# Two cross-attention layers on one core: work moved in the first blocks and in the drain

## The edit

`hold_clock` multiplies a matrix of constants and throws the product away; it stands at the start (17), before `mean_x` of the first step (5) and in the third step (9, and 3 after each of three groups of maxima). The norm of layer 0 for the last block is computed while the block before is in layer 1's attention, with other buffers. In the drain the maximum of layer 1 is subtracted by a product with `select` instead of rows of `qs` written by DMA. `folds_1` moves from the second step's layer-0 maxima to its layer-1 maxima, `weights_q1_lo` from the second step to the first, `wq0` is loaded first, and the first key loads are issued by ScalarE. The sums for layer 0's deviation and the mean of layer 1 swap their PSUM banks.

```diff
+        last_n0, last_sq = x_raw[:, 0], x_raw[:, 1]
+        def deviation_bank(l, tail):
+            return psA[:, 0, :] if tail and l == 0 else psF[:, 1, :]
+        def normalised(l, tail):
+            return last_n0 if tail and l == 0 else n[l][:]
...
 # SyncE
+            load("wq0", raw_wq0[:], chunked(wqT0))
             load_tile(Tile(0, 0))
-            load("wq0", raw_wq0[:], chunked(wqT0))
...
             store_keys(0)
-            stack_keys(0, Tile(0, 0))
...
-                if ty is not None:
+                if tx is not None and ty is not None:
                     spread_maximum(ty)
...
 # TensorE
+            def hold_clock(out, n):
+                for _ in range(n):
+                    pe.matmul(out[:, 0:P], f(ones[:]), f(ones[:]), start=True, stop=True)
...
+            pe.wait_ge(ones_set, 1)
+            hold_clock(psS[:, 0, :], 17)
             pe.wait_ge(loaded["wk0"], 16)
...
             def turn_max(l, t, tx, ty):
-                if l == 0 and ty is not None:
-                    wait(pe, dev_step[0], ty.count(2, 1))
-                elif l == 0:
+                if l == 0 and ty is None:
...
+                if tail:
+                    pe.matmul(out, ks[l][0:Q_MAX, p, :], qs[0:Q_MAX, p // PPC, p % PPC, :], start=True, stop=False)
+                    if p == 0:
+                        wait(pe, nm_ready[1], t.count(1, 1))
+                    last = pe.matmul(out, select[0:H, p, :], nmx[0:H, :], start=False, stop=True)
+                else:
+                    last = pe.matmul(out, ks[l][:, p, :], qs[:, p // PPC, p % PPC, :], ...)
...
 # attention: last block's sum of squares, in the attention of the block before it
+                if l == 1 and tx is not None and tn is None:
+                    wait(pe, sq_ready[0], tx.count(1, 1))
+                    for m in range(KC):
+                        last = pe.matmul(deviation_bank(0, True), f(ones[:]), last_sq[:, m, :], start=m == 0, stop=m == KC - 1)
+                    last.then_inc(var_ready[0], 1)
...
 # TensorE, drain_step
-                    w2(to, 0, 0, FG // 2, ty, tv)
-                    wait(pe, sqsum_ready[0], ty.count(1, 1))
-                    wait(pe, att_ready[1], tv.count(KC, KC))
-                    statistic(psF[:, 0, :], sqsum[:], var_ready[0])
-                    w2(to, 0, FG // 2, FG, ty, tv)
-                    wait(pe, zsum_ready, tv.count(1, 1))
-                    statistic(psF[:, 1, :], zsum[:], mean_ready)
-                    w2(to, 1, 0, FG - SUB, ty, tv)
+                    w2(to, 0, 0, FG, ty, tv)
+                    w2(to, 1, 0, 2, ty, tv)
                     for m in range(KC):
                         q1(ty, m, None)
-                    wait(pe, sqsum_ready[1], tv.count(1, 1))
-                    statistic(psF[:, 1, :], zsum[:], var_ready[1])
+                    wait(pe, att_ready[1], tv.count(KC, KC))
+                    wait(pe, zsum_ready, tv.count(1, 1))
+                    statistic(psF[:, 0, :], zsum[:], mean_ready)
                     for i in range(SUB):
+                        if i == SUB - 1:
+                            wait(pe, sqsum_ready[1], tv.count(1, 1))
+                            statistic(psF[:, 1, :], zsum[:], var_ready[1])
                         scores_max(1, ty, i)
-                        w2(to, 1, FG - SUB + i, FG - SUB + i + 1, ty, tv)
+                        w2(to, 1, 2 + i, 3 + i, ty, tv)
                     turn_max(1, ty, None, ty)
+                    w2(to, 1, 2 + SUB, FG, ty, tv)
                     attention(1, ty, None, None, ty, tv, to)
...
 # TensorE, step
+                if third:
+                    wait(pe, pr_ready[1], tv.count(PAIRS, PAIRS))
+                    hold_clock(psS[:, 0, :], 9)
...
                     if tv is not None:
-                        wait(pe, att_ready[1], tv.count(KC, KC))
-                    statistic(psF[:, 0, :], sqsum[:], var_ready[0])
+                        wait(pe, refined[1], tv.count(2 * KC, 2 * KC - 1))
+                    statistic(psF[:, 1, :], sqsum[:], var_ready[0])
...
                     scores_max(0, tx, i)
+                    if third and i < SUB - 1:
+                        wait(pe, q_lo_ready[0], tx.count(KC, KC))
+                        hold_clock(psA[:, 0, :], 3)
...
                     if first and i < SUB - 1:
-                        context_values(raw_wv0, 1 + i)
+                        context_values(raw_wv0, i)
...
-                if second:
-                    folds_1(0, FG // 2)
                 turn_max(0, tx, tx, ty)
-                if second:
-                    folds_1(FG // 2, FG)
+                if first:
+                    context_values(raw_wv0, B - 1)
...
+                    if second and i < SUB - 1:      # after scores_max(1, ty, i)
+                        folds_1(*((0, FG - 2), (FG - 2, FG - 1), (FG - 1, FG))[i])
...
+                if first:
+                    hold_clock(psS[:, 1, :], 5)
                 mean_x(tx, ty)
...
 # ScalarE
             queries(0, Tile(0, 0))
+            act.wait_ge(kt_stored[0], 16 * 2 * KC)
+            for to, src in key_rows(0, 0):
+                act.dma_start(to, src).then_inc(ks_loaded[0], 16)
...
+                    if p == PPC + 1 and tn is None:
+                        wait(act, c0_copied, tx.count(KC, KC))
+                        act.activation(last_sq, c0[:], ACT.Square).then_inc(sq_ready[0], 1)
...
+                if tn is None:
+                    deviation(0, tx, True)
+                else:
...
 # DVE, end of a step
-                    for c in range(KC):
-                        normalise(1, ty, (c,))
-                        residual_1(ty, (c,))
+                    normalise(1, ty, (0,))
+                    residual_1(ty, (0,))
+                    if tn is None:
+                        inverse_deviation(0, tx, True)
+                        normal(0, tx, True)
+                    normalise(1, ty, (1,))
+                    if tn is None:
+                        normal_lo(0, tx, True)
+                    residual_1(ty, (1,))
```

More of the change, by code:

```diff
@@ L310, in run_steps, with key_rows @@
                 peeled(t)
+        last_n0, last_sq = x_raw[:, 0], x_raw[:, 1]
[3 more added lines that the diff above has]
+            return last_n0 if tail and l == 0 else n[l][:]
         def w2_bank(ty):
             return psA if ty is None else psP
+        def key_rows(l, b):
+            for row, table in ((Q_HI, kt_dram[l][0]), (Q_LO, kt_dram[l][0]), (Q_AGAIN, kt_dram[l][1])):
+                for i in range(2):
+                    r = row + DH * i
+                    src = table[b, :, :] if isinstance(b, int) else table[bass.ds(b, 1), :, :].rearrange("b d s -> (b d) s")
+                    src = src.rearrange("(q i d) s -> i d q s", i=2, d=DH)[i]
+                    yield f(ks[l][r:r + DH, :, i * KEYS:(i + 1) * KEYS]), src
         block = ctx.enter_context(nc.Block())
@@ L372, in stack_keys @@
                 wait_alone(sp, sync_passed, (kt_stored[l], 16 * 2 * KC), (st_ready[l], t.count(PAIRS, 0)))
[L373 to L379, removed]
+                for to, src in key_rows(l, t.batch()):
+                    sp.dma_start(to, src).then_inc(ks_loaded[l], 16)
             def store_tile(t):
@@ L513, in folds_1 @@
                     pe.wait_ge(loaded["w1"], 16)
-                    pe.wait_ge(v2_ready, 2)
+                    pe.wait_ge(att_ready[0], KC + 1)
                 for g in range(g0, g1):
@@ L584, in turn_max @@
                 wait(pe, mx_ready[l], t.count(SUB * KC, SUB * KC))
-                if l == 0 and ty is not None:
-                    wait(pe, dev_step[0], ty.count(2, 1))
-                elif l == 0:
+                if l == 0 and ty is None:
                     pe.wait_ge(kt_lo_ready, KC)
-                elif tx is not None:
+                elif l == 1 and tx is not None:
                     wait(pe, att_ready[0], tx.count(KC, KC))
@@ L594, in turn_max, with scores_pair @@
                 last.then_inc(mt_ready[l], 1)
-            def scores_pair(l, t, p):
+            def scores_pair(l, t, p, tail=False):
                 if p == 0:
@@ L601, in scores_pair @@
                         wait(pe, ks_loaded[l], 16 * N_KEYS * t.batch() + 16 * N_KEYS)
-                    if l == 1:
+                    if l == 1 and not tail:
                         wait(pe, nmx_loaded, t.count(32, 32))
@@ L606, in scores_pair @@
                 out = psS[:, p % 2, :]
-                last = pe.matmul(out, ks[l][:, p, :], qs[:, p // PPC, p % PPC, :], start=True, stop=l == 1 and t.half > 0)
+                if tail:
[4 more added lines that the diff above has]
+                else:
+                    last = pe.matmul(out, ks[l][:, p, :], qs[:, p // PPC, p % PPC, :], start=True, stop=l == 1 and t.half > 0)
                 if l == 0:
@@ L611, in scores_pair @@
                     last = pe.matmul(out, select[:, p, :], nm0[:], start=False, stop=True)
-                elif t.half == 0:
```

(123 more changed lines are left out.)

16 lines of the change are left out of this document (4 added, 12 removed).

## The computation

```python
# x (4, 1024, 256), ctx (4, 64, 256); 16 heads of 16; float32
q = split_heads(x @ Wq0.T + bq0); k = split_heads(ctx @ Wk0.T + bk0); v = split_heads(ctx @ Wv0.T + bv0)
a = softmax(where(mask, -inf, q @ k.T * 0.25)) @ v
x = layernorm(x + merge(a) @ Wo.T + bo) * g0 + be0
q = split_heads(x @ Wq1.T + bq1); k, v = the same of ctx with Wk1, Wv1
a = softmax(where(causal, q @ k.T / 4, -1e9)) @ v          # query i sees keys 0..i of 64
y = layernorm(merge(a) + x) * g1 + be1
out = gelu(y @ W1.T + b1) @ W2.T + b2 + y                  # 256 -> 1024 -> 256
```

## The kernel as it stood

| | |
|---|---|
| time, median of 3 | 543.67 us (543.02 to 543.82) |
| profiled execution | 543.34 us, span 541.5 us |
| TensorE (PE) busy | 493.3 us, 91% |
| DVE / ScalarE (ACT) / GpSimd (POOL) busy | 332.6 / 301.3 / 204.9 us |
| chain that ended last | PE 77%, DVE 8%, ACT 5%, SyncE's DMA issues 4%, DMA 3% |

### Its profile

One profiled execution on the slowest core, in us unless ns is written; L12 is line 12 of the kernel. 1 busy time (PEld: TensorE's weight loads), 2 busy tenths in 40 slices (PEclk: granted clock), 3 DMA queues, 4 the chain that ended last, 5 costly groups with the idle time before them and its releaser, 6 DMA issues.

```text
span 541.5 us, 6964 instructions
## 1 busy us (share of the span) xinstructions
PE 493.3 (91%) x2228; PEld 328.8 (61%) x2228; DVE 332.6 (61%) x461; ACT 301.3 (56%) x459; POOL 204.9 (38%) x161
## 2 busy tenths in 40 slices
PE   3889896967999999999999999999999998859997
PEld 2637553623585768665757576666666675525776
DVE  4626866377556876488649774877487747743311
ACT  2146252433786378626872687358835873346680
POOL 6203230241085307640663156513633253004652
PEclk9988877786999999999999999999999999978999
DMA  7681605041131624061507150615041500320011
GB/s 242 145 262 40 156 18 129 6 109 48 45 75 31 163 57 98 1 157 41 119 1 168 43 131 2 143 53 116 2 112 59 117 4 0 89 70 0 1 39 41
DMA packets 36543, 42.43 MB, mean 78 GB/s; under 512 B 15650, under 2 KB 19364, under 8 KB 36516
## 3 DMA queue, kind: packets, MB, share of 16 engines
q1 hardware_dynamic: 35684, 41.30, 30.1%
q10 hardware_dynamic: 832, 0.80, 0.5%
HBM read 11.41 MB, written 5.24 MB: 31 GB/s over the span
## 4 chain that ended last, share of the span: by engine, by line
PE 77%; DVE 8%; ACT 5%; SPq 4%; DMA 3%; issue 2%; POOL 0%; DVEq 0%; ACTq 0%
PE psP L456 9%; PE psP L457 8%; PE psP L458 8%; PE psS L607 7%; PE psS L578 5%; PE psA L463 4%; PE psA L465 4%; PE psA L464 4%; PE psF L711 4%; PE psF L623 3%; PE psS L611 3%; PE psP L623 3%; PE psF L626 3%; PE psP L626 3%; PE psS L580 2%
## 5 line engine op out<-in xcount | busy, mean ns | idle before, releaser
L1427 POOL TENSOR_TENSOR h_lo<-h_f,h_hi 128x512 fp32r<-128x512 f32 x64 | 86.3, 1363 | 174.9 <-ACT h_hi L932 174.7
L951 ACT ACTIVATE probs<-psS 128x512 f32<-128x512 f32 x128 | 70.1, 593 | 48.0 <-PE psS L611 20.3
L1183 DVE TENSOR_REDUCE mx<-psS 128x8 f32<-128x512 f32 x128 | 82.6, 684 | 22.9 <-PE psS L580 11.6
L578 PE MATMUL psS<-kb_hi,q_hi 128*128 128x512 f32 x128 | 57.4, 479 | 8.5 <-DVE mx L1183 7.0
L607 PE MATMUL psS<-qs,ks 128*128 128x512 f32 x128 | 57.5, 470 | 8.3 <-DMA qs<-nmx 4.6
L456 PE MATMUL psP<-n_hi,w_hi 128*128 128x512 f32 x128 | 52.1, 407 | 1.1 <-DVE n_lo L1223 0.6
L926 ACT ACTIVATE h_f<-psP,b1f 128x512 f32<-128x512 f32 x64 | 43.9, 686 | 12.7 <-PE psP L458 8.9
L457 PE MATMUL psP<-n_lo,w_hi 128*128 128x512 f32 x128 | 50.1, 392 | 0.0
L458 PE MATMUL psP<-n_hi,w_lo 128*128 128x512 f32 x128 | 50.0, 390 | 0.0
L607 PEld LDWEIGHTS psS<-qs,ks 128*128 128x128 f32 x128 | 26.2, 206 | 34.1 <-issue 13.6
L456 PE MATMUL psP<-h_hi,w_hi 128*128 128x512 f32 x96 | 41.6, 434 | 0.0
(11 more groups left out here) (152 smaller groups left out, 1035.5 us busy)
## 6 DMA issues: line engine op xcount, KB each, us to landing
qs<-q_hi SPq DMA_DIRECT2D x128, 128.0 KB, 2.3
qs<-q_lo SPq DMA_DIRECT2D x64, 128.0 KB, 2.3
x_raw<-in_xT SPq DMA_DIRECT2D x8, 512.0 KB, 4.1
outT<-res SPq DMA_DIRECT2D x16, 256.0 KB, 2.1
ks<-kt_hi_scratch SPq DMA_DIRECT2D x32, 32.0 KB, 1.9
raw_w<-in_w1T SPq DMA_DIRECT2D x1, 1024.0 KB, 7.4
raw_w<-in_w2T SPq DMA_DIRECT2D x1, 1024.0 KB, 9.8
raw_wq<-in_wqT SPq DMA_DIRECT2D x2, 256.0 KB, 4.8
```

Source lines behind the costliest of these rows:

```text
L578: last = pe.matmul(psS[:, c, :], q_hi[l][:, c, tok], kb_hi[l][:, c, :], start=True, stop=not masked)
L951: act.activation(probs[:, p % NPB, :], psS[:, p % 2, :], ACT.Exp, scale=SCALE).then_inc(pr_ready[l], 1)
L1183: dve.tensor_reduce(mx[l][:, i, c * HC:(c + 1) * HC], psS[:, c, :].rearrange("p (h k) -> p h k", k=KEYS), AXX, ALU.max).then_inc(mx_ready[ ...
L1427: pool.tensor_tensor(h_lo[:, g, :], h_f[:, g % NHF, :], f(h_hi[:, g, :]), ALU.subtract).then_inc(h_lo_ready, 1)
```

## Measured

The edit saved 3.1% of the run time.

| | before | changed |
|---|---|---|
| time, median of 4 | 543.42 us (543.02 to 543.82) | 525.55 us (524.76 to 527.35) |
| profiled span | 541.5 us | 525.3 us |
| TensorE busy | 493.3 us | 496.8 us |
| mean granted clock of TensorE | 0.950 | 0.968 |

The ratio is 0.9691, with a 95% interval of 0.9656 to 0.9726: faster by 17.9 us. In three later sessions the kernel before took anything from 535.5 to 543.9 us, with a mean granted clock from 0.965 down to 0.946 (medians 537.98, 538.25 and 540.59 us). The changed kernel was repeated in one of them, beside the first two experiments, and took 525.45 us there (524.29 to 525.78; ratio 0.9704, 0.9667 to 0.974). So the experiments are judged by their distance from these 525.5 us, all but the first two across sessions.

The account below looks back on a forecast made before the run. TensorE was taken to bound the kernel, busy for 91% of the span. The gains 4 + 4.5 + 3 + 5 = 16.5 us turn 543.7 into 527 us, range 519 to 536.

Parts of the forecast that it names:

- Opening: First block: keys on ScalarE's queue, wq0 first and a raised clock let query stacking start 4 us earlier, all on the chain.
- Second block: Folds and wq1's low halves move to where TensorE waits: 5.6 us off the chain, 4.5 counted for possible projection delay.
- Clock: First and third blocks: throwaway products win back 3 us of what is lost there to a lowered TensorE clock.
- Drain: Last block: norm computed in the attention before starts queries 5 us earlier, 2.24 us maxima DMA goes; 5 us counted.
- Loop: Middle blocks: TensorE nearly always busy; swapping two PSUM banks and moving two waits counts as nothing.

Follow-up runs that it names:

- the first two experiments: Changed kernel with only the opening put back, 530.34 us; changed kernel with only the folds and low halves of wq1 put back, 523.02 us.

## Looking back

### Why the prediction was right in total and wrong in two steps

The forecast was 527 us, the time 525.55 us. That the total came out so near is in part luck: one term of 4.5 us turned out a loss of 2.4 us, and the kernel before was measured at the slow end of what it takes. The main cause of the outcome is that the stacking of queries in SBUF, which scores wait for, starts earlier in two places: in the first block, worth 4.9 us (530.34 us with the opening alone put back), and in the last, where the norm ahead of its queries is now computed inside another block's attention and the drain has a new order, worth 5.4 us together (530.16 us with the whole drain put back, 524.77 us with only its maximum put back).

- **Opening, forecast 4 us: right, 4.9.** The keys' DMA issues left the queue ahead of the queries; the first stacking starts at 13.90 instead of 19.59 us, the first scores at 24.89 instead of 29.27 us. The last 128 KB took 3.71 us to land instead of 2.35 us, so 5.7 us at the issue became 4.4 at the scores.
- **Second block, forecast 4.5 us: failed.** The folds (products that carry a norm's offset into w1's bias) and the low halves of wq1 were to move to where TensorE waits. The step counted what left the chain (5.6 us) and not what ends next there. The scores also wait for their stacked queries. In the kernel before these had landed at 65.97 us, and the scores started at 69.03 us, so 3.1 us was the most that taking work out of their way could give. In the changed kernel with folds and low halves put back, they landed 0.7 us ahead of the scores, so the folds filled a wait, and that kernel took 523.02 us: the part costs 2.4 us. Of this cost the traces show 0.7 us: the moved low halves take 3.25 us of DVE beside GpSimd instead of 0.87 us and hold up the projection that the queries come from. The prediction had set aside 1.1 us for such a delay. Where the rest lies is open; the low halves put back alone gave 525.18 us. The lead did grow by 3.1 us from the first block's scores to the second's, so that gain belongs to other parts of the change, and no run tells which.
- **Clock, forecast 3 us: the size is not shown, and it is another kind of gain.** The products do not win 3 us in every run; they shut out a slower outcome. Without any the kernel took 522.89 us once and 529.5 to 532.6 us three times; without those in the third block 522.8 to 523.7 us three times and 529.7 to 530.7 us three times. In the traces of a slower run of each the clock is lowered in the third block (0.64 and 0.68 from 120 to 130 us, 1.00 with the products). Between the two groups lie all eight runs of the changed kernel, 524.3 to 527.4 us, so where the clock holds without them the products may cost some 2 us; the two were not measured side by side. The 543 us of before is itself the upper end of 535.5 to 543.9 us, so part of the 17.9 us is that the slower outcome was measured before.
- **Drain, forecast 5 us: right in size, 4.6, wrong in its parts.** The norm and the new order give 5.4 us. The DMA that spreads the maxima, counted as 2.24 us gained, brought nothing: its replacement, products of 96 and 16 rows in turn, takes 0.42 us each instead of 0.23, then runs at half clock for part of the time or all of it, and the kernel with the DMA took 524.77 us. With the same products on all 128 rows it took 521.43 us; so this cost of 4.1 us lies in the new products' form.
- **Loop, forecast nothing: nearly right.** The lead grows from 12.5 to 14.0 us over its blocks; it was not tested which of the moved waits does it.

The parts undone one at a time give 4.9 + 4.6 - 2.4 = 7.1 us, and 12.1 us with 5.0 us for the products, which goes by the median without any of them, where three of four runs lie in the slower group. Measured side by side, the two kernels are 15.1 us apart (540.59 - 525.45). The parts may overlap in the first three blocks; the rest is open.

### What to carry to other kernels

When work is taken off a chain, look up which other wait of the same instruction ends next, and put the moved work where its engine's neighbour is idle, not only the engine itself. A shorter wait can be paid for in the instructions that replace it: compare the time per instruction of the new form with the old one's, shape by shape. Where a kernel's times fall into two groups, compare groups and medians of many runs before giving a part of the change its microseconds.

### What the runs showed of the hardware

- Products of 96 and of 16 rows in turn follow each other in 0.42 us at full clock, those of 128 rows in 0.23 us, and the first of 96 rows behind 128 rows also in 0.23 us. The loads of 96 and 16 rows took 0.19 and 0.18 us, so 0.42 us is about what 0.23 us of product and a load that is not hidden add to, an estimate from these rows. The Trainium skill, "TensorEngine Tiling (Array Packing)", Key Properties, has it that a change of tiling mode drains TensorE. 0.42 against 0.23 us would fit that, but no run shows that 96 and 16 rows in turn are such a change. Whether it is a drain or the unhidden load that takes the 0.19 us isn't told apart by these runs.
- One DVE operation on 128x256 with two SBUF inputs took 0.48 us alone, 2.06 and 1.26 us while GpSimd ran its own two-input operations. The Trainium skill, "GPSIMD Engine Reference", Specifications, states that GpSimd and VectorE share SBUF interfaces and contend when a DVE instruction has two SBUF inputs; these numbers agree, though no run moved GpSimd's operations alone.
- With scores of 128 rows and no DMA to wait for, the granted clock of the last block's attention stayed at 1.00 (2.4 GHz) though TensorE was busy for only 5.79 of 8 us. With those of 96 and 16 rows it fell to 0.50 (1.2 GHz) after 4.00 us busy of 4.00, and stayed there for 12.5 us; in a second trace of the same kernel the mean over 12.5 us of it was 0.73. Here the busier TensorE had the lower clock.
